# A convolution, attention and expert kernel on eight cores: the unread TensorE products in its last stages are left out

## The diff under test

The number of unread products of `stay_warm` becomes 0 in all three places of the last stages; the loop then issues nothing. `WARM_START`, the four products ahead of the first convolution, stays at 4. Nothing else changes.

```diff
-WARM_START, WARM, WARM_OUT = 4, 7, 5
+WARM_START, WARM, WARM_OUT = 4, 0, 0
```

## What the kernel has to compute

```python
# x: (4, 64, 64, 128)
# layer 0: gated ResNet block with causal attention
c1 = conv3x3(elu(x), W1) + b1
c2 = conv3x3(c1, W2) + b2
a, b = split(c2); c3 = a * sigmoid(b)
q, k, v = c3 @ Wq + bq, c3 @ Wk + bk, c3 @ Wv + bv
probs = softmax(causal(q @ k.T / 4)); atten = probs @ v
t = x + c3 + tile(atten, 8) @ W3 + b3
# layer 1: attention without softmax, then experts
n = layernorm(t); t = t + (n @ n.T) @ n
n = layernorm(t)
probs = softmax(n @ gate_w.T + gate_b, axis=tokens)
topv, topi = top_k(probs over tokens, 8)      # for each of 64 experts
pooled = sum_k(n[topi] * topv)                # (batch, expert, channel)
h = gelu([pooled, 1] @ weight1)               # (batch, expert, 512)
out = [h, 1] @ weight2                        # (batch, expert, 128)
t = t + scatter_add(topi, out * topv)
```

## Where the time went without the edit

| | before |
|---|---|
| median of the timed runs | 361.37 us (358.8 to 361.88) |
| the profiled execution's own time | 362.11 us |
| its span, slowest core (core 2) | 359.9 us |
| spans of the eight cores | 355.7 to 359.9 us |
| TensorE busy over the span | 333.6 us (93%) |
| VectorE, ScalarE, GpSimd busy | 250.0, 187.9, 100.7 us |
| mean granted TensorE clock, core 2 / all cores | 0.993 / 0.993 to 1.000 |
| unread products of `stay_warm`, records | 28 (two for each float32 product) |
| the two expert products on the chain of waits (L1182, L1201) | 13.98 and 7.12 us |

### Profiler output for the unedited kernel

One profiled execution on the slowest core, in us unless ns is written; L12 is line 12 of the kernel. 1 busy time (PEld: TensorE's weight loads), 2 busy tenths in 40 slices (PEclk: granted clock), 3 DMA queues, 4 the chain that ended last, 5 costly groups with the idle time before them and its releaser, 6 DMA issues.

```text
span 359.9 us, 6422 instructions; the slowest of 8 cores (355.7 to 359.9 us)
## 1 busy us (share of the span) xinstructions
PE 333.6 (93%) x2388; PEld 242.5 (67%) x2388; DVE 250.0 (69%) x578; ACT 187.9 (52%) x335; POOL 100.7 (28%) x133
## 2 busy tenths in 40 slices
PE   0898999999999999999999998999999899798994
PEld 0487989899978988877856754655545576674222
DVE  2989978978797778588688789889321477691033
ACT  2478645526245445454545665666799477531001
POOL 6000054759593452322401211102010146300000
PEclk9999999999999999999999999999999999899999
DMA  7710110200001001001010029529500199459903
GB/s 134 248 65 3 36 39 7 86 2 0 3 0 32 0 2 29 2 1 32 0 31 0 2 97 283 235 84 288 242 2 1 43 309 353 153 188 304 328 3 117
DMA packets 8030, 34.02 MB, mean 95 GB/s; under 512 B 1344, under 2 KB 1984, under 8 KB 4800
## 3 DMA queue, kind: packets, MB, share of 16 engines
q1 hardware_dynamic: 8000, 33.62, 28.7%
HBM read 32.57 MB, written 1.05 MB: 93 GB/s over the span
## 4 chain that ended last, share of the span: by engine, by line
PE 66%; DVE 11%; issue 2%; ACT 1%; POOL 1%; DVEq 0%; POOLq 0%; ACTq 0%
PE ps L801 17%; PE ps L933 9%; PE ps L903 7%; PE ps L881 7%; PE ps L1182 4%; DVE mpart L1637 4%; PE ps L1007 3%; PE ps L1060 2%; PE ps L950 2%; PE ps L1020 2%; PE ps L1201 2%; PE ps L863 1%; PE ps L1091 1%; PE ps L1162 1%; PE ps L999 1%
## 5 line engine op out<-in xcount | busy, mean ns | idle before, releaser
L1352 ACT ACTIVATE ex<-ps 128x512 f32<-128x512 f32 (+1 forms) x136 | 74.2, 586 | 53.4 <-PE ps L903 42.7
L1637 DVE TENSOR_REDUCE mpart<-ps 128x1 f32<-128x512 f32 (+2 forms) x144 | 87.0, 639 | 21.0 <-PE ps L881 18.8
L801 PE MATMUL ps<-cp,w2s 128*128 128x256 f32 (+1 forms) x576 | 89.5, 291 | 0.8 <-DVE cp L1605 0.6
L801 PEld LDWEIGHTS ps<-cp,w2s 128*128 128x128 f32 x576 | 78.7, 189 | 12.3 <-issue 7.8
L881 PE MATMUL ps<-kst,qst 128*128 128x512 f32 (+2 forms) x144 | 55.4, 404 | 0.4 <-DVE qm L1660 0.2
L903 PE MATMUL ps<-qm,kst 128*128 128x512 f32 (+2 forms) x144 | 52.0, 394 | 0.8 <-DVE qm L1660 0.3
L933 PE MATMUL ps<-ex,vs 128*17 128x512 f32 (+2 forms) x288 | 38.2, 562 | 0.2 <-ACT ex L1352 0.2
L881 PEld LDWEIGHTS ps<-kst,qst 128*128 128x128 f32 x144 | 26.5, 189 | 14.1 <-ACT ex L1352 5.3
L801 PE MATMUL ps<-xp,w1s 128*128 128x256 f32 (+1 forms) x252 | 34.3, 287 | 0.8 <-DVE xp L1568 0.8
L903 PEld LDWEIGHTS ps<-qm,kst 128*128 128x128 f32 x144 | 25.9, 188 | 12.6 <-ACT ex L1352 6.9
L801 PEld LDWEIGHTS ps<-xp,w1s 128*128 128x128 f32 x252 | 31.9, 189 | 2.5 <-issue 2.0
(11 more groups left out here) (224 smaller groups left out, 552.4 us busy)
## 6 DMA issues: line engine op xcount, KB each, us to landing
wa<-in_f SPq DMA_DIRECT2D x11, 1024.0 KB, 13.3
late<-in_f SPq DMA_DIRECT2D x6, 1024.0 KB, 14.7
xn<-in_x_nat SPq DMA_DIRECT2D x8, 256.0 KB, 3.4
zt<-in_f SPq DMA_DIRECT2D x2, 1024.0 KB, 6.7
T<-in_f SPq DMA_DIRECT2D x2, 1024.0 KB, 8.0
z<-in_f SPq DMA_DIRECT2D x2, 1024.0 KB, 11.9
xi<-in_x_cm SPq DMA_DIRECT2D x6, 320.0 KB, 2.9
T<-in_w SPq DMA_DIRECT2D x1, 1152.0 KB, 11.2
```

Source lines behind the costliest of these rows:

```text
L801: mm = pe.matmul(acc[:, a, dst, :], w[:, wi, dy, form, lo:lo + C], x[:, xi_, src, form, :], start=(m == wi == xi_ == 0), stop=(m >= HALF - ...
L1352: act.activation(ex[:, n % ESL, 0:w], ring(("exp", g, u))[:, 0:w], ACT.Exp).then_inc(e_out.sem, 1)
L1637: dve.tensor_reduce(mpart[:, g % 2, r, c:c + 1], ring(st)[:, 0:w], AX.X, ALU.max).then_inc(smax.sem, 1)
```

## A guess before measuring

The prediction took the last 42 us as a serial chain of VectorE and TensorE work ending in stores. It summed 361.4 - 0.05 (direct gain) + 1.1 (clock falls) = 362.5 us, range 360.2 to 364.8 us.

## Timing with the edit

Slower: a run takes 0.77% more time than it did.

| | before | changed |
|---|---|---|
| median of 12 executions each, in turn | 359.3 us (358.8 to 361.88) | 363.65 us (360.97 to 400.8) |
| ratio | | 1.0077, 95% interval 1.0046 to 1.0107 |
| the profiled execution's own time / its span | 362.11 / 359.9 us | 364.66 / 362.4 us |
| mean span over all cores | 356.8 us (from the comparison of the first four experiments) | 358.9 us |
| instructions, TensorE busy | 6422, 333.6 us | 6366, 333.6 us |

The account below looks back on a forecast made before the run.

Parts of the forecast that it names:

- Nothing is won directly, 0 to 0.1 us: Ahead of the first transpose and the last matmuls: unread products delay almost nothing real; direct gain 0 to 0.1 us.
- A hole of about 2 us makes the clock fall, for about 3.4 us: Ahead of the first transpose: TensorE idles 2.2 us, the clock may fall to 1.2 GHz for 3.4 us.
- Turning and pooling lose 1.4 us: Behind the first hole: turning and pooling, busy about 80% of their 6.6 us, lose 1.4 us if the clock falls.
- The forecast's way to over 1% slower: Both falls hit the slowest core, the first lasting into the expert stage for another 1.7 us: 365.5 us; slower, chance 0.19.
- The last matmuls lose 1.0 us: At the end: a fall could catch about half of the last 1.95 us of matmuls, another 1.0 us.
- Each fall has a chance near one half on any core, so I expect 1.1 us of the 2.4: Both holes: each fall has a chance near one half per core, the slowest of eight counts; about 1.1 us expected.
- The two falls were taken as independent: Pooling and last matmuls: each fall was given its own chance near one half on any core.

Follow-up runs that it names:

- the first four experiments: Against the kernel before: seven products ahead of the pooling removed, 1.0047; those at the end removed, 0.9996; three instead of seven, 1.0004; 8 columns instead of 128, 1.0071.

## Afterwards

### Why the prediction was right in its direction and small in its size

The main cause: without the unread products TensorE has two idle holes, and behind each of them the granted clock is at 1.2 GHz instead of 2.4 GHz for part of the work that sets the end. In the profile, pooling takes 8.16 us instead of 6.56 (mean of the cores) and the last sixteen matmuls 3.11 instead of 1.96. With only the products ahead of the pooling removed, the kernel took 1.0047 times as long and the mean core 1.3 us more; with only those at the end removed, 0.9996 times and 0.0 us more; with both, 1.0077 times and about 2.0 us more (measured again beside the kernel before: 1.0044 times and 1.9 us). Per core it adds up: 1.60 (pooling) + 1.08 (last matmuls, 3.11 against the 2.03 that the same view gives at the full clock without products ahead) - 0.05 (their earlier start) - 0.53 (shorter tail) = 2.1 us.

- **"Nothing is won directly, 0 to 0.1 us": right.** The first transpose waits for VectorE with and without the block (2.07 us idle instead of 0.33). At the end, the last matmuls begin 0.06 us behind VectorE's product instead of 0.11: 0.05 us won, as forecast.
- **"A hole of about 2 us makes the clock fall, for about 3.4 us": right for seven of eight cores.** The granted clock of core 2 is 0.82, 0.50 and 0.83 in three stretches of 2 us, 3.4 us at the lower level (1.2 GHz), and on this core it falls only after the hole, when the work has come back. On one core (core 6) the fall lasted twice as long. The Trainium skill, in "TensorE: Matmul & The Clock Gate", section "What's actually happening", says that the default state is the throttled one and that activity releases it; this trace agrees, 1.00 ahead of the hole, 0.50 behind it.
- **"Turning and pooling lose 1.4 us": right within 0.2.** They lost 1.6 us on the mean core, 1.25 to 2.5 by core; core 6, at the lower level for 6.1 us of its 9.1, lost the 2.5. The forecast's way to over 1% slower, a fall that lasts into the expert products, came on no core: they took 13.98 and 7.12 us on all eight, as before.
- **"The last matmuls lose 1.0 us": 1.08 us by themselves, 0.5 for the end.** What was missing is that the store hides some of it: the four parts of the output are stored one after the other, and with slower matmuls the first part is stored while the last is computed (on core 2 its store is issued 0.95 us ahead of the matmuls' end, before the change 0.08 us). The tail behind the last matmul became 0.53 us shorter (3.89 instead of 4.42).
- **"Each fall has a chance near one half on any core, so I expect 1.1 us of the 2.4": the step that failed.** It was read from a fall that the kernel before already has at about 308 to 314 us, on four of its eight cores. The new hole is 1.5 to 2.7 us of idle time in one piece, and with no products in it pooling was slow on 23 of 24 cores, in three profiled executions. With three of the seven products left, over two profiled executions, pooling was slow on 7 of the 9 cores that idled 1.8 us, and on none of the 7 that idled 0.7 to 1.3 us. These 7 already had a fall some 10 us before, but that by itself does not protect: with no products left, 9 of 10 such cores fell again. So the chance goes by how deep the hole is on a core, and most of the 2.4 us came, on nearly every core.
- **The two falls were taken as independent: wrong.** In the profiled executions without the products at the end, where the pooling had the fall, the end had it too, 19 cores of 19; where it had not, 4 of 13. So the blocks at the end cost nothing measurable when removed alone, and about 0.6 to 0.7 us per core (1.9 or 2.0 - 1.3) when the first is gone as well. Why the first fall brings the second stays open: the work between them is the same (the expert products take 13.98 and 7.12 us in every one), only later by the 1.1 to 2.5 us lost. That more than the core's own work decides is shown by two cores of one execution with the same 1.8 us hole, of which one fell. The time at which the work comes is a likely candidate, as the full clock between the two falls lasts the same 30.7 us on all 19 cores, wherever in the work the first began; no run moved the work in time with all else the same, so it is not shown.
- **The time itself.** The forecast was 362.5 us, from 360.2 to 364.8, and 363.65 us was measured. That it lies so close is in part luck: the forecast started from a median of 361.4 us, and the kernel before has 359.3 us in the comparison, because the late first input puts its median in the other cluster. The change itself is 2.8 us by the slowest core, where 1.1 was forecast.

What the products do was tested by making them narrow: with the same 14 products (28 matmul records and 28 weight loads) moving 8 columns instead of 128, the kernel took 1.0071 times as long, as if they were gone. The same section of "TensorE: Matmul & The Clock Gate" in the Trainium skill says that the hardware does not count instructions; the run with narrow products agrees: the same number of instructions, and the clock low in the pooling on eight of eight cores.

### What to carry to other kernels

Unread products in a TensorE hole are free as long as they end before the awaited operand arrives, and what they buy is the clock of the work behind the hole; price the hole by the TensorE work that follows it on the path to the end (here 1.3 us for one, nothing measurable for the other alone). Before removing them, look on every core how deep the hole becomes, not only whether a fall was seen somewhere: the clock fell on none of 7 cores with 0.7 to 1.3 us idle, on 7 of 9 with 1.8 us, both with three products left, and on 23 of 24 with 1.5 to 2.7 us and no products. That counts for products of 128 columns: behind products of 8 columns the clock fell on all eight cores, with 0.3 to 1.0 us idle. When two such holes follow each other, test them together as well as singly, since here the second's loss came with the first's.

### What was not expected of the hardware

- Narrow products held nothing: 1.73 us of records with 14 weight loads ahead of the pooling, and the clock still fell on all eight cores.
- Two cores with the same instructions, the same idle time (1.81 and 1.82 us) and the same start within 0.02 us got different clocks, 1.00 and 0.78 in the same 2 us.
- Without the products at the end, a fall was followed by a second one on 19 of 19 cores, each time after 30.7 us at the full clock, in which TensorE was busy for most of the time (27.06 us on core 2).
- A slower TensorE at the very end shortened what follows it: the tail behind the last matmuls went from 4.42 to 3.89 us.
